# The order of two steps in every slot of a fused attention block, on ScalarE and VectorE, with shifted places in its tables

## The chip, the cores and the metric

The kernel runs on one core of a Trainium2 chip. Its time is the device time of one execution in microseconds (us), of which three runs were taken; one more view, the profile, comes from one of these executions. The engines are TensorE (PE in the rows, its weight loads PEld), VectorE (DVE), ScalarE (ACT), GpSimd (POOL) and SyncE (SP), which issues all loads and stores here. Each engine runs its own list of instructions in order; between engines they wait on semaphores.

## What is computed

Two layers on x of 8 batches x 512 rows x 256 columns. The first is a small adapter: down to 64 columns, gelu, an expert matrix chosen for each batch, up to 256, plus the residual, and a layer norm. The second is an attention block with 16 heads of 16 columns, a bias of 512 x 512 for each head and a mask, and a feed-forward part of 1024 columns:

```python
x = _ln(src) * (1.0 + scale) + shift
q, k, v = x @ Wq + bq, x @ Wk + bk, x @ Wv + bv      # each split into 16 heads of 16
scores = einsum('bhqd,bhkd->bhqk', q / math.sqrt(HEAD_DIM), k)
scores = scores + attention_bias
scores = jnp.where(src_mask, -jnp.inf, scores)
probs = jax.nn.softmax(scores, axis=-1)
x = x + (einsum('bhqk,bhkd->bhqd', probs, v) @ Wo + bo)
h = _ln(x) * g2 + beta2
return x + _gelu2(h @ W1 + b1) @ W2 + b2
```

## The kernel before

The 4096 rows are cut into 16 chunks of 256 rows. The program is a pipeline of 17 iterations (the loop of `each_iteration`), each of 32 slots. Iteration i does the attention of chunk i, the normalization and the keys of chunk i + 2, the queries and values of chunk i + 1, the output projection and second norm of chunk i - 1 and the feed-forward part of chunk i - 2. In odd iterations that still have a batch to come it also does the adapter's down projection and its gelu (`adapter_gelu`), for which ScalarE loads a table of functions, and another one behind it. Iterations 2 to 13 have all of these stages; the first two have no feed-forward part, the last ones no norm and keys, and iteration 14 on use tables of their own (`mid_at`, `ffn_at`).

A slot t is half a head of the chunk: 128 queries against 512 keys. It has four steps on three engines, and move and turn belong to the slot four earlier (`LAG` is 4):

- score (line 806, TensorE): one matmul of 512 columns into one of two banks `sc`. It waits until find max of slot t - 2, which used that bank, is done.
- turn (line 813, TensorE): four transposes of the probabilities of slot t - 4 into one of two banks `tp`. It waits for soften of that slot, and until the move of the slot two before it has emptied the bank.
- find max (line 1338, VectorE): adds the score to the masked bias in `bias_s` and writes the row's maximum `mx`.
- soften (line 952, ScalarE): the exponential with the row's sum.
- move (line 958 on ScalarE, line 1345 on VectorE): copies the turned probabilities from `tp` to `pT`. Of the 32 moves of an iteration VectorE makes 11 (`DVE_MOVES`), ScalarE 21.

GpSimd subtracts the mask from the bias of each head, and SyncE loads the bias eight heads ahead.

All other work is placed by hand in tables: a number such as 10.3 is a place in the iteration, slot 10 at its third part. `each_slot` calls the steps of t, then a first function, the steps of t + 0.3, a second function, and the steps of t + 0.6. On TensorE the first is score and the second turn. The steps that the change and the prediction speak of: the feed-forward matmuls `w1` (lines 716 and 718, into bank `lc`), each pair of which waits until the gate before has emptied `lc`; `tanh` (line 918, ScalarE) and `gate` (line 1297, VectorE) behind them; the key projection `k` (line 582, into bank `lb`), which waits for the copy `xT1` (line 843, ScalarE) of the transposed rows and for the queries' last correction; on ScalarE the rounding of queries and keys (`q` and `k`, lines 852, 856, 864 and 869), on VectorE their corrections (lines 1152, 1157, 1165 and 1171); `m2` (line 1089 at place 10.6), the second half of the modulation; `st0` and `mv0` (lines 1077 and 1084), a norm's statistics; `widen` (line 938, ScalarE), which spreads the inverse sums; and `hT` (line 910, ScalarE). DVE instructions of find max come with a second one that reads out the maximum, soften's with one that reads the sum.

Of the kernel before, what the change touches and what calls it, by code (L numbers as in the profile page):

```python
# [29 lines left out]
LAG = 4  # L30
# [10 lines left out]

PE_AT = dict(up=0.3, v=(1.0, 2.0), q=(8.6, 10.0), xt1=12.6, k=(15.6, 16.3), down=(24.3, 25.3),
             pv=((14.0, 15.0), (22.0, 23.0), (30.0, 31.0), (6.0, 7.0)), spread=(23.3, 7.3))
ACT_AT = dict(q=(11.0, 12.3), widen=(18.3, 2.3), spread=(24.6, 8.0), k=(17.0, 18.0), xT1=14.0, gelu=26.6)
DVE_AT = dict(x1=1.6, st0=2.3, mv0=2.6, v=3.0, n1=4.0, n2=6.3, st1=7.0, mv1=7.6, m1=8.3, m2=10.6, q=(11.6, 13.0),
              k=(17.6, 18.6), recip=(17.6, 1.6), ctx=(25.3, 9.3))
SP_AT = dict(tail=1.0, x=3.0, q=13.6, stack=(17.0, 19.0, 26.0), mask=12.0, mod=12.3, xt=27.0, k=19.6,  # L50
             keys=(20.3, 22.0, 27.0))
POOL_AT = dict(rs0=6, rs1=8, xs=10, mask=16, rs2=16)
MID = dict(wo=(21.0, 21.6), x2=22.6, copy=23.0, st2=23.6, mv2=24.3, hn=27.0, ht=28.6)
FFN = dict(hT=30.0, w1=(3.0, 4.0, 8.0, 9.0, 13.0, 13.6, 17.6, 18.3), tanh=(5.0, 9.6, 14.3, 19.0),
           gate=(6.0, 10.3, 15.3, 19.6), w2=(19.0, 20.0, 23.6, 24.6, 25.6, 26.0, 27.0, 28.0), out=29.6, store=31.0)
GATE = 1.702 / 2
LAST = NCH
# [25 lines left out]
def ffn_at(f):  # L83

    at, i = dict(FFN, hT=FFN["hT"] - TI), f + 2
    if f == NCH - 3:
# [21 lines left out]
def wait(eng, sem, value):  # L108

    if value <= 0:  # L110
        return
    eng.wait_ge(sem, value)


def apart(eng):

    eng.nop(nofuse=True)


def on_act(n):  # L120

    return n % TI not in DVE_MOVES
# [7 lines left out]
def head_of(hh):  # L130

    return 8 * (hh // 8) + 2 * (hh % GH) + hh // GH % 2
# [8 lines left out]
def each_slot(i, t, steps, first, second):  # L141

    steps(float(t), round(float(TI * i + t), 1))
    first()
    steps(round(t + 0.3, 1), round(TI * i + t + 0.3, 1))
    second()
    steps(round(t + 0.6, 1), round(TI * i + t + 0.6, 1))


def build(nc, x, x_t, t_tok, e_tok, bias, mask, downT, upT, up_b, experts, gamma, beta,  # L150
# [16 lines left out]
    with ExitStack() as ctx:  # L167
        def sb(name, shape, dt=F32):
            return ctx.enter_context(nc.sbuf_tensor(name, shape, dt))
# [42 lines left out]
        xT1 = [sb(f"xT1{n}", [P, CT, CH]) for n in range(2)]  # L212
# [20 lines left out]
        hT = sb("hT", [P, CT, CH])  # L233
# [318 lines left out]
        def _(pe):  # L552
# [117 lines left out]
            def body(i, attn, prev, nxt, pre, qv, down):  # L670
                a, c = i + 2, i + 1
                AT = PE_AT

# [158 lines left out]
        def _(act):  # L832
# [57 lines left out]
            def body(i, attn, prev, nxt, pre, qv, down):  # L890
                a, c = i + 2, i + 1
                AT = ACT_AT

# [52 lines left out]
                def soften(t):  # L946
                    hh, j = t // 2, t % 2
                    act.wait_ge(s["smax"], TI * i + t + 1)
                    if t % (TI // 2) == 0:
                        wait(act, s["d_recip"], 2 * (i - 1) + t // (TI // 2) + 1)  # L950
                    tile = bias_s[:, (H * i + hh) % NB, j, :]
                    act.activation(tile, tile, ACT.Exp, bias=mx[:, t:t + 1], scale=-1.0,  # L952
                                   accum_out=sums[:, j, head_of(hh):head_of(hh) + 1]).then_inc(s["probs"], 1)

                def move(n):
                    act.wait_ge(s["pt_ready"], n + 1)
                    wait(act, s["pv_done"], n // TG - 1)
                    act.copy(pT[n // TG % 2][:, n // 2 % GH, :, (n % 2) * P:(n % 2 + 1) * P],  # L958
                             tp[n % 2][:, :].rearrange("p (k q) -> p k q", k=KT)).then_inc(s["copied_a"], 1)

                for t in range(TI):
                    n = TI * i + t - LAG
                    each_slot(i, t, steps, lambda: move(n) if (attn if t >= LAG else prev) and on_act(n) else None,
                              lambda: soften(t) if attn else None)

            each_iteration(body)


        @block.vector
        def _(dve):  # L970
# [270 lines left out]
            def body(i, attn, prev, nxt, pre, qv, down):  # L1241
# [90 lines left out]
                def find_max(t):  # L1332
                    n = H * i + t // 2
                    dve.wait_ge(s["sc_ready"], TI * i + t + 1)
                    dve.wait_ge(s["masked"], n + 1)
                    apart(dve)
                    tile = bias_s[:, n % NB, t % 2, :]
                    dve.tensor_tensor_reduce(out=tile, in0=sc[t % 2][:, :], in1=tile, scale=1.0, scalar=BIG,  # L1338
                                             op0=ALU.add, op1=ALU.min, accum_out=mx[:, t:t + 1]
                                             ).then_inc(s["smax"], 1)  # L1340

                def move(n):
                    dve.wait_ge(s["pt_ready"], n + 1)
                    wait(dve, s["pv_done"], n // TG - 1)
                    dve.tensor_copy(pT[n // TG % 2][:, n // 2 % GH, :, (n % 2) * P:(n % 2 + 1) * P],  # L1345
                                    tp[n % 2][:, :].rearrange("p (k q) -> p k q", k=KT)).then_inc(s["copied_v"], 1)

                for t in range(TI):
                    n = TI * i + t - LAG
                    each_slot(i, t, steps, lambda: move(n) if (attn if t >= LAG else prev) and not on_act(n) else None,  # L1350
                              lambda: find_max(t) if attn else None)

            each_iteration(body)


# [61 lines left out]
```

## Time and profile before

| | |
|---|---|
| median of three runs | 1006.18 us (1001.26 to 1006.79) |
| the profiled execution's own time | 1006.79 us |
| its span, from the first to the last instruction | 1004.9 us |
| TensorE busy | 917.4 us, 91% |
| weight loads busy | 664.1 us, 66% |
| VectorE busy | 712.9 us, 71% |
| ScalarE busy | 708.7 us, 71% |
| GpSimd busy | 685.0 us, 68% |
| mean granted clock of TensorE | 0.971 |

The shares are means over the whole span, with its start and its end. What an engine costs the kernel at one place is read from that place: from its instructions in order of time, and from what ended the idle time in front of them.

### The profile page before, as it was taken

Reading aid. Unit: us, or ns where it says so; the run is one execution under the profiler, and the core shown is the slowest. Engines: PE = TensorE matmul, PEld = TensorE weight load, DVE = VectorE, ACT = ScalarE, POOL = GpSimd, SP = SyncE. Lnnn points to the kernel's source line nnn. Section 1 sums busy time; section 2 is a strip of 40 time slices with the busy share of each in tenths; the row PEclk is TensorE's granted clock in tenths of the full one; section 3 lists DMA queues with packets and bytes.
Section 4 is the critical chain, followed back from the end, with each engine's and each line's share of the span. In section 5 each row is a group of like instructions: output and inputs, shape, how many; then the busy total and the mean of one; then the engine's idle time right before and its main releaser. Section 6 shows DMA issues by size and latency. Waiting matters only on the chain. (4 is left out here: it accounts for less than half of the span.)

```text
span 1004.9 us, 20949 instructions
## 1 busy us (share of the span) xinstructions
PE 917.4 (91%) x6621; PEld 664.1 (66%) x6621; DVE 712.9 (71%) x1911; ACT 708.7 (71%) x1675; POOL 685.0 (68%) x391
## 2 busy tenths in 40 slices
PE   4566888899999999999999999999999999999977
PEld 1334555677676776777776776777777777677755
DVE  5846787677687876777687876777677877675541
ACT  2236888678697777778697777778697777767541
POOL 2427995878677876878677875978677877775500
PEclk8778999999999999999999999999999999999998
DMA  5299979676897669766887669776876669664200
GB/s 165 78 246 331 288 231 255 202 217 201 235 270 215 209 204 266 217 208 196 243 260 214 210 206 266 221 211 195 244 237 210 198 203 274 209 183 145 74 11 11
DMA packets 147950, 207.42 MB, mean 206 GB/s; under 512 B 14385, under 2 KB 62322, under 8 KB 147842
## 3 DMA queue, kind: packets, MB, share of 16 engines
q1 hardware_dynamic: 147842, 206.09, 69.4%
q8 instruction: 55, 0.90, 0.4%
q14 instruction: 53, 0.43, 0.1%
HBM read 185.05 MB, written 20.99 MB: 205 GB/s over the span
## 5 line engine op out<-in xcount | busy, mean ns | idle before, releaser
L490 POOL TENSOR_TENSOR bias_s<-mask_f,bias_s 128x1024 f32<-128x1024 f32 x256 | 603.0, 2370 | 193.2 <-DMA bias_s<-in_bias 192.5
L952 ACT ACTIVATE bias_s<-bias_s,mx 128x512 f32<-128x512 f32 x512 | 370.8, 724 | 189.4 <-DVE mx L1338 186.0
L1338 DVE CUSTOM_DVE_ANT_0 bias_s<-sc,bias_s 128x512 f32<-128x512 f32 x512 | 345.3, 681 | 73.3 <-PE sc L806 69.2
L813 PE MATMUL tp<-ident,bias_s 128*128 128x128 f32 x2048 | 309.2, 274 | 5.6 <-ACT pT L958 3.7
L813 PEld LDWEIGHTS tp<-ident,bias_s 128*128 128x128 f32 x2048 | 253.0, 141 | 80.3 <-issue 11.7
L806 PE MATMUL sc<-stk,stq 128*128 128x512 bf16 x512 | 196.5, 384 | 40.6 <-DVE mx L1338 38.5
L958 ACT COPY pT<-tp 128x512 f32<-128x512 f32 x336 | 193.9, 577 | 35.6 <-PE tp L813 34.3
L1345 DVE COPY pT<-tp 128x512 f32<-128x512 f32 x176 | 121.4, 690 | 93.3 <-PE tp L813 93.3
L772 PE MATMUL pv<-pT,v_all 128*32 128x256 f32 x2048 | 136.8, 385 | 0.1
L735 PE MATMUL la<-w_s,act_s 128*128 128x256 f32 x512 | 128.3, 380 | 0.5 <-DVE act_s L1297 0.5
L718 PE MATMUL lc<-hT,w_s 128*128 128x256 f32 x464 | 122.6, 388 | 0.0
L806 PEld LDWEIGHTS sc<-stk,stq 128*128 128x128 bf16 x512 | 49.9, 97 | 109.1 <-DVE mx L1338 53.7
L952 ACT ACTIVATION_READ_ACCUMULATOR bias_s<-bias_s,mx 128x1 f32 x512 | 97.2, 190 | 0.0
L735 PEld LDWEIGHTS la<-w_s,act_s 128*128 128x128 f32 x512 | 89.2, 190 | 9.1 <-DVE act_s L1297 0.7
L718 PEld LDWEIGHTS lc<-hT,w_s 128*128 128x128 f32 x464 | 81.3, 195 | 11.3 <-issue 0.5
L772 PEld LDWEIGHTS pv<-pT,v_all 128*32 128x32 f32 x2048 | 53.7, 109 | 48.2 <-issue 20.9
L500 POOL TENSOR_SCALAR rs<-mv 128x2 f32<-128x2 f32 x48 | 9.2, 191 | 85.3 <-DVE mv L1084 82.8
L1297 DVE SCALAR_TENSOR_TENSOR act_s<-th,lc 128x512 f32<-128x512 f32 x57 | 38.9, 683 | 30.4 <-ACT th L918 30.4
L1338 DVE DVE_READ_ACCUMULATOR2_ANT mx<- 128x1 f32 x512 | 42.4, 83 | 0.0
L501 POOL TENSOR_TENSOR rs<-rs,powc 128x2 f32<-128x2 f32 x48 | 33.4, 696 | 4.0
L716 PE MATMUL lc<-b1sel,b1p 128*128 128x256 bf16 x116 | 32.2, 278 | 3.2 <-ACT hT L910 3.2
L918 ACT ACTIVATE th<-lc 128x512 f32<-128x512 f32 x57 | 33.7, 590 | 0.0
(188 smaller groups left out, 844.3 us busy)
## 6 DMA issues: line engine op xcount, KB each, us to landing
bias_s<-in_bias SPq DMA_DIRECT2D x256, 512.0 KB, 4.3
stq<-q_parts SPq DMA_DIRECT2D x128, 96.0 KB, 3.7
stk<-k_parts SPq DMA_DIRECT2D x128, 96.0 KB, 3.9
k_parts<-kb SPq DMA_DIRECT2D x32, 192.0 KB, 2.3
q_parts<-qb SPq DMA_DIRECT2D x32, 192.0 KB, 2.4
xT<-in_x_t SPq DMA_DIRECT2D x8, 512.0 KB, 6.4
k_parts<-kb SPq DMA_DIRECT2D x32, 128.0 KB, 2.2
stq<-q_parts SPq DMA_DIRECT2D x64, 64.0 KB, 4.0
```

The costliest lines, as they stand in the source:

```text
L490: pool.tensor_tensor(tile, mask_f[:, :, :], tile, ALU.subtract).then_inc(s["masked"], 1)
L718: last = pe.matmul(h, w1_s[:, ct, ft * P:(ft + 1) * P], hT[:, ct, :], start=False, stop=(ct == CT - 1))
L735: last = pe.matmul(rows, act_s[:, ft, j * P:(j + 1) * P], w2_s[:, ft, :], start=False, stop=(ft == FT - 1))
L772: last = pe.matmul(pv[32 * h:32 * h + 32, 0:CH], v[:, kt, col:col + 2 * HD], pT[gi % 2][:, h, kt, :], start=(g % 2 == 0 and kt == 0), stop ...
L806: pe.matmul(sc[t % 2][:, :].rearrange("p (e k) -> p e k", e=2), stq[:, hh, j * P:(j + 1) * P], stk[:, :, hh, :], start=True, stop=True).th ...
L813: last = pe.transpose(tp[n % 2][:, kt * P:(kt + 1) * P], bias_s[:, n // 2 % NB, n % 2, kt * P:(kt + 1) * P], ident[:, :])
L918: act.activation(tanh_of(f, p), w1_bank(f, p)[:, :], ACT.Tanh, scale=GATE).then_inc(s["a_th"], 1)
L952: act.activation(tile, tile, ACT.Exp, bias=mx[:, t:t + 1], scale=-1.0, accum_out=sums[:, j, head_of(hh):head_of(hh) + 1]).then_inc(s["prob ...
L958: act.copy(pT[n // TG % 2][:, n // 2 % GH, :, (n % 2) * P:(n % 2 + 1) * P], tp[n % 2][:, :].rearrange("p (k q) -> p k q", k=KT)).then_inc( ...
L1297: dve.scalar_tensor_tensor(out=act_s[:, 2 * p:2 * p + 2, :].rearrange("p c n -> p (c n)"), in0=tanh_of(f, p), scalar=1.0, in1=w1_bank(f, p ...
L1338: dve.tensor_tensor_reduce(out=tile, in0=sc[t % 2][:, :], in1=tile, scale=1.0, scalar=BIG, op0=ALU.add, op1=ALU.min, accum_out=mx[:, t:t + ...
L1345: dve.tensor_copy(pT[n // TG % 2][:, n // 2 % GH, :, (n % 2) * P:(n % 2 + 1) * P], tp[n % 2][:, :].rearrange("p (k q) -> p k q", k=KT)).th ...
```

## The change

The two functions that ScalarE and VectorE hand to `each_slot` change places: soften and find max of slot t are now the first, the move of slot t - 4 the second. A step whose place ends in .3 thereby falls on the other side of both. In the tables the key projection goes from 15.6 and 16.3 to 15.3 and 16.0 on TensorE, its rounding on ScalarE from 17.0 and 18.0 to 16.6 and 17.6, the first correction on VectorE from 17.6 to 17.3; four of the eight feed-forward matmul steps go 0.3 to 0.7 of a slot forward.

```diff
--- before.py
+++ after.py
@@ -41,17 +41,16 @@
 
 
 
-
-PE_AT = dict(up=0.3, v=(1.0, 2.0), q=(8.6, 10.0), xt1=12.6, k=(15.6, 16.3), down=(24.3, 25.3),
+PE_AT = dict(up=0.3, v=(1.0, 2.0), q=(8.6, 10.0), xt1=12.6, k=(15.3, 16.0), down=(24.3, 25.3),
              pv=((14.0, 15.0), (22.0, 23.0), (30.0, 31.0), (6.0, 7.0)), spread=(23.3, 7.3))
-ACT_AT = dict(q=(11.0, 12.3), widen=(18.3, 2.3), spread=(24.6, 8.0), k=(17.0, 18.0), xT1=14.0, gelu=26.6)
+ACT_AT = dict(q=(11.0, 12.3), widen=(18.3, 2.3), spread=(24.6, 8.0), k=(16.6, 17.6), xT1=14.0, gelu=26.6)
 DVE_AT = dict(x1=1.6, st0=2.3, mv0=2.6, v=3.0, n1=4.0, n2=6.3, st1=7.0, mv1=7.6, m1=8.3, m2=10.6, q=(11.6, 13.0),
-              k=(17.6, 18.6), recip=(17.6, 1.6), ctx=(25.3, 9.3))
+              k=(17.3, 18.6), recip=(17.6, 1.6), ctx=(25.3, 9.3))
 SP_AT = dict(tail=1.0, x=3.0, q=13.6, stack=(17.0, 19.0, 26.0), mask=12.0, mod=12.3, xt=27.0, k=19.6,
              keys=(20.3, 22.0, 27.0))
 POOL_AT = dict(rs0=6, rs1=8, xs=10, mask=16, rs2=16)
 MID = dict(wo=(21.0, 21.6), x2=22.6, copy=23.0, st2=23.6, mv2=24.3, hn=27.0, ht=28.6)
-FFN = dict(hT=30.0, w1=(3.0, 4.0, 8.0, 9.0, 13.0, 13.6, 17.6, 18.3), tanh=(5.0, 9.6, 14.3, 19.0),
+FFN = dict(hT=30.0, w1=(3.0, 4.0, 8.0, 9.0, 12.3, 13.0, 17.0, 18.0), tanh=(5.0, 9.6, 14.3, 19.0),
            gate=(6.0, 10.3, 15.3, 19.6), w2=(19.0, 20.0, 23.6, 24.6, 25.6, 26.0, 27.0, 28.0), out=29.6, store=31.0)
 GATE = 1.702 / 2
 LAST = NCH
@@ -960,8 +959,8 @@
 
                 for t in range(TI):
                     n = TI * i + t - LAG
-                    each_slot(i, t, steps, lambda: move(n) if (attn if t >= LAG else prev) and on_act(n) else None,
-                              lambda: soften(t) if attn else None)
+                    each_slot(i, t, steps, lambda: soften(t) if attn else None,
+                              lambda: move(n) if (attn if t >= LAG else prev) and on_act(n) else None)
 
             each_iteration(body)
 
@@ -1347,8 +1346,8 @@
 
                 for t in range(TI):
                     n = TI * i + t - LAG
-                    each_slot(i, t, steps, lambda: move(n) if (attn if t >= LAG else prev) and not on_act(n) else None,
-                              lambda: find_max(t) if attn else None)
+                    each_slot(i, t, steps, lambda: find_max(t) if attn else None,
+                              lambda: move(n) if (attn if t >= LAG else prev) and not on_act(n) else None)
 
             each_iteration(body)
```

Line numbers behind line 44 are one lower in the changed kernel. ScalarE in iteration 4, from soften of slot 9 to the copy of `xT` at place 14.0, before:

```order
L952 ACTIVATE bias_s,sums<-bias_s,mx 128x512
L918 ACTIVATE th<-lc 128x512
L958 COPY pT<-tp 128x4x128
L952 ACTIVATE bias_s,sums<-bias_s,mx 128x512
L852 ACTIVATE qb<-lb,nbq 128x256 x2
L958 COPY pT<-tp 128x4x128
L952 ACTIVATE bias_s,sums<-bias_s,mx 128x512
L856 CAST qb<-lb 128x512
L952 ACTIVATE bias_s,sums<-bias_s,mx 128x512
L958 COPY pT<-tp 128x4x128
L952 ACTIVATE bias_s,sums<-bias_s,mx 128x512
L843 COPY xT<-la 128x512
```

and now, from move 5, which stands directly behind soften 9, to the same copy:

```order
L957 COPY pT<-tp 128x4x128
L917 ACTIVATE th<-lc 128x512
L951 ACTIVATE bias_s,sums<-bias_s,mx 128x512
L957 COPY pT<-tp 128x4x128
L851 ACTIVATE qb<-lb,nbq 128x256 x2
L951 ACTIVATE bias_s,sums<-bias_s,mx 128x512
L957 COPY pT<-tp 128x4x128
L951 ACTIVATE bias_s,sums<-bias_s,mx 128x512
L855 CAST qb<-lb 128x512
L951 ACTIVATE bias_s,sums<-bias_s,mx 128x512
L957 COPY pT<-tp 128x4x128
L842 COPY xT<-la 128x512
```

Between soften 9 and the tanh there is now move 5, and the cast of the queries (line 856, now 855) stands behind soften 12 and no longer in front of it.

TensorE in the same iteration, from score 12 to score 13, before:

```order
L806 MATMUL sc<-stk,stq 128x512
L813 MATMUL tp<-ident,bias_s 128x128 x4
L556 MATMUL la<-ident,xm 128x128 x4
L716 MATMUL lc<-b1sel,b1p 128x256
L718 MATMUL lc<-hT,w_s 128x256 x2
L806 MATMUL sc<-stk,stq 128x512
```

and now:

```order
L805 MATMUL sc<-stk,stq 128x512
L715 MATMUL lc<-b1sel,b1p 128x256
L717 MATMUL lc<-hT,w_s 128x256 x2
L812 MATMUL tp<-ident,bias_s 128x128 x4
L555 MATMUL la<-ident,xm 128x128 x4
L715 MATMUL lc<-b1sel,b1p 128x256
L717 MATMUL lc<-hT,w_s 128x256 x2
L805 MATMUL sc<-stk,stq 128x512
```

The feed-forward step of 13.0 (lines 716 and 718) stands between score 12 and turn 8, and that of 13.6 in front of score 13.

ScalarE in the same iteration, from soften of slot 17 to the tanh of place 19.0, before (row 1 is move 12):

```order
L958 COPY pT<-tp 128x4x128
L952 ACTIVATE bias_s,sums<-bias_s,mx 128x512
L864 ACTIVATE kb<-lb,vec 128x256 x2
L952 ACTIVATE bias_s,sums<-bias_s,mx 128x512
L869 CAST kb<-lb 128x512
L958 COPY pT<-tp 128x4x128
L938 COPY rwide<-rinv 128x256
L952 ACTIVATE bias_s,sums<-bias_s,mx 128x512
L918 ACTIVATE th<-lc 128x512
```

and now, from move 12 as well:

```order
L957 COPY pT<-tp 128x4x128
L863 ACTIVATE kb<-lb,vec 128x256 x2
L951 ACTIVATE bias_s,sums<-bias_s,mx 128x512
L868 CAST kb<-lb 128x512
L951 ACTIVATE bias_s,sums<-bias_s,mx 128x512
L937 COPY rwide<-rinv 128x256
L957 COPY pT<-tp 128x4x128
L917 ACTIVATE th<-lc 128x512
```

The rounding of the keys (line 864, now 863) stands directly behind move 12, and move 14 (the last COPY of `tp`) behind soften 18 and the widening.

## Rows read from the trace of the kernel before

**Rows 1.** Busy time by stretch, iterations 6 and 7: stretch, its length, each engine's busy us (instructions), clock, DMA share, GB/s

```profile
397.06:452.23 55.17, 54.13 (x413) 40.54 (x411) 42.94 (x115) 42.99 (x105) 44.78 (x25) 1.00 0.73 226
452.23:509.71 57.48, 56.44 (x417) 40.77 (x414) 42.93 (x115) 45.34 (x106) 40.29 (x24) 1.00 0.80 225
```

**Rows 2.** Order of time, TensorE, iteration 6: start, us, engine, line, operation, out<-in, count, [idle before <- releaser]

```profile
412.73 0.38 PE L806 MATMUL sc<-stk,stq 128*128 128x512 bf16 x1
...
414.24 0.38 PE L806 MATMUL sc<-stk,stq 128*128 128x512 bf16 x1
...
414.90 0.38 PE L806 MATMUL sc<-stk,stq 128*128 128x512 bf16 x1
415.11 0.60 PE L813 MATMUL tp<-ident,bias_s 128*128 128x128 f32 x4
416.75 0.39 PE L806 MATMUL sc<-stk,stq 128*128 128x512 bf16 x1 [1.04 <-DVE mx L1338]
...
424.15 1.03 PE L582 MATMUL lb<-xT,wk_s 128*128 128x256 f32 x4
...
432.28 0.38 PE L806 MATMUL sc<-stk,stq 128*128 128x512 bf16 x1
```

**Rows 3.** Order of time, VectorE, slots 9 to 13 of iteration 6

```profile
413.28 0.69 DVE L1338 CUSTOM_DVE_ANT_0 bias_s<-sc,bias_s 128x512 f32<-128x512 f32 x1 [1.03 <-PE sc L806]
...
415.39 0.69 DVE L1297 SCALAR_TENSOR_TENSOR act_s<-th,lc 128x512 f32<-128x512 f32 x1 [1.41 <-ACT th L918]
416.00 0.68 DVE L1338 CUSTOM_DVE_ANT_0 bias_s<-sc,bias_s 128x512 f32<-128x512 f32 x1
...
416.61 0.87 DVE L1089 SCALAR_TENSOR_TENSOR xm<-la,rs,mod 128x256 f32<-128x256 f32 x2
417.39 0.68 DVE L1338 CUSTOM_DVE_ANT_0 bias_s<-sc,bias_s 128x512 f32<-128x512 f32 x1
...
420.29 0.69 DVE L1157 TENSOR_TENSOR qb<-lb,qb 128x512 bf16<-128x512 f32 x1
420.89 0.68 DVE L1338 CUSTOM_DVE_ANT_0 bias_s<-sc,bias_s 128x512 f32<-128x512 f32 x1
```

**Rows 4.** Order of time, ScalarE, the same slots

```profile
413.58 0.58 ACT L958 COPY pT<-tp 128x512 f32<-128x512 f32 x1 [0.81 <-PE tp L813]
414.06 0.73 ACT L952 ACTIVATE bias_s<-bias_s,mx 128x512 f32<-128x512 f32 x1
...
414.78 0.58 ACT L918 ACTIVATE th<-lc 128x512 f32<-128x512 f32 x1
...
416.73 0.72 ACT L952 ACTIVATE bias_s<-bias_s,mx 128x512 f32<-128x512 f32 x1 [0.89 <-DVE mx L1338]
...
422.34 0.56 ACT L843 COPY xT<-la 128x512 f32<-128x512 f32 x1
```

**Rows 5.** Order of time, TensorE and VectorE, slots 2 to 5 of iteration 6

```profile
400.96 0.38 PE L806 MATMUL sc<-stk,stq 128*128 128x512 bf16 x1
...
405.08 0.60 PE L813 MATMUL tp<-ident,bias_s 128*128 128x128 f32 x4
...
401.37 0.73 DVE L1077 BATCH_NORM_STATS2 st<-la 128x6 f32<-128x256 f32 x2
402.02 0.67 DVE L1338 CUSTOM_DVE_ANT_0 bias_s<-sc,bias_s 128x512 f32<-128x512 f32 x1
...
403.35 0.68 DVE L1338 CUSTOM_DVE_ANT_0 bias_s<-sc,bias_s 128x512 f32<-128x512 f32 x1
```

**Rows 6.** Order of time, ScalarE, rounding of keys and widening, iteration 6

```profile
428.19 0.82 ACT L864 ACTIVATE kb<-lb,vec 128x256 bf16<-128x256 f32 x2
...
430.91 0.42 ACT L938 COPY rwide<-rinv 128x256 f32<-128x256 f32 x1
```

**Rows 7.** Order of time, ScalarE's move and TensorE's turn, end of iteration 7

```profile
509.90 0.57 ACT L958 COPY pT<-tp 128x512 f32<-128x512 f32 x1
...
510.79 0.60 PE L813 MATMUL tp<-ident,bias_s 128*128 128x128 f32 x4
```

## The prediction

> **What bounds the kernel now.** I read the busy time by stretches first, then TensorE's rows of one iteration, then what VectorE and ScalarE did in TensorE's one gap, and last the program's order, before and after, to see who stands behind whom. An iteration is 32 slots; slot t issues score t and turn t-4 on TensorE, "find max" t on VectorE, "soften" t on ScalarE, and move t-4 on one of the last two (from ScalarE in slots 0 to 11, 13, 16, 18, 20, 22, 23, 25, 26 and 30).
>
> In iteration 6 TensorE is busy for 54.13 of 55.17 us, in iteration 7 for 56.44 of 57.48 (2.3 us more, for the adapter of the next batch) [rows 1]; idle time is 1.04 us in each. The reader is to see in these two rows that nothing but TensorE's own instructions and one gap fill an iteration, at the full clock (1.00, the 2.4 GHz level). VectorE and ScalarE are busy for 43 us of 55, so they have room on average, and what counts is who waits for whom at one place.
>
> The gap lies between score 11 and score 12 [rows 2]. A slot with nothing but score and turn takes 0.66 us (414.24 to 414.90), 0.21 of it for the score, so a turn takes 0.45. Turn 7, begun at 415.11, is over at 415.56, and score 12 begins at 416.75: 1.19 us later. The program lets it wait for find max 10, whose bank it overwrites. VectorE's rows say why that is late [rows 3]: VectorE had been idle for 1.41 us in front of the gate (line 1297, place 10.3), which stands in the program ahead of find max 10 and waits for a tanh on ScalarE. The tanh stood behind move 5 and soften 9 [rows 4].
>
> **The change, part by part.** The swap of the two calls takes move t-4 from before to behind soften t, and from before to behind find max t. It also carries every step with a .3 in its place to the other side of one of them. No instruction is added or removed, no DMA is moved, and TensorE's instructions only change order. So the sum is one of waits. I price each place as a chain of links, each the distance of two starts in the rows:
>
> - score to find max 0.55 (412.73 to 413.28, across [rows 2, 3]); find max to the next on VectorE 0.61 (416.00 to 416.61); find max to soften 0.73 (416.00 to 416.73, across [rows 3, 4]).
> - soften to the next on ScalarE 0.72, a move to the next 0.48 [rows 4]; tanh to the gate 0.61; a step of two halves on VectorE 0.78 (416.61 to 417.39).
> - end of a result to TensorE 0.07 (find max 10 starts at 416.00, is 0.68 long, score 12 starts at 416.75).
>
> What the swap gains: find max 10 no longer stands behind the gate, so the wait of 1.19 us at score 12 goes, and VectorE follows TensorE's own order (score, then turn). What it costs: turn t-2 overwrites the bank that move t-4 empties. Before, a move on ScalarE could begin as soon as its turn was done. Now it has score, find max, soften and move in front of it, 0.55 + 0.73 + 0.72 + 0.58 + 0.07 = 2.65 us from score t, and TensorE reaches turn t-2 after two slots and 0.21 us. Two slots are worth 1.3 to 4 us, so it bites where short slots stand together or where something lengthens the chain. Four places:
>
> *A, turn 1 in slot 5.* Score 2 is at 400.96 [rows 5]; find max 2 can start at 401.51. Before, between the starts of find max 2 and find max 3 lay 1.33 us; now the two statistics of place 2.3 (0.65, 401.37 to 402.02) come between as well, so find max 3 starts at 403.49. Soften 3 at 404.22, the move of slot 3 at 404.94, its end 405.52, turn 1 at 405.59. TensorE would be there at 405.08: a wait of 0.51 us where there was none.
>
> *B, slots 9 to 15.* Here the chain runs, in the new order, score 9, find max 9 (0.55), soften 9 (0.73), move 5 (0.72), tanh (0.48), gate (0.61), modulate (0.61), find max 11 (0.78), query correction (0.61), find max 12 (0.78), soften 12 (0.73), query cast (0.72), second correction (0.61), find max 13 (0.60 [rows 3]), soften 13 (0.73), move 9 (0.72), copy of xT (0.48), its 0.56 and 0.07 until the key projection may start: 11.09 us. Before, TensorE took from score 9 at 412.73 to the key projection at 424.15 [rows 2] 11.42 us with the gap in it; in the new order turn 11 (0.45) stands behind that projection's first half, which leaves 10.97. So the stall of 1.19 us is removed and what takes its place is 0.12 us longer: a wait for move 5 at turn 7, one for the gate at the feed-forward matmul moved to 12.3, and above all one for xT at 15.3. Net +0.12 us.
>
> *C, turn 16 in slot 20.* From score 16: find max 0.55, soften 0.73, move 12 0.72, then 0.48 to the key rounding of 0.82 [rows 6], the key correction on VectorE 0.78, move 13 0.61, find max 18, soften 18 0.73, widening 0.72, its 0.42 [rows 6], move 14 0.58, 0.07: 7.21 us, with the small reciprocal in between left out. TensorE: from score 15 (424.15 less 0.66, 423.49) to score 20 at 432.28 [rows 2] it is 8.79 us of work, of which score 0.21, two key halves of 0.86 (1.03 long, 0.17 of it under the next as 0.60 is for a turn of 0.45) and a turn now lie before score 16, 2.38 in all. That leaves 6.41, and 0.21 to turn 16: 6.62. A wait of 0.59 us.
>
> *D, turn 28 after an adapter iteration.* ScalarE comes out of two table loads late: the move of slot 30 starts at 509.90, is 0.57 long, and turn 28 starts at 510.79 [rows 7] with 0.32 us to spare. Now soften 30 goes ahead of it (0.72) and one move goes ahead of the table load (0.48): its end is 511.67, turn 28 at 511.74, a wait of 0.95 us.
>
> The sum: A, B and C, 0.51 + 0.12 + 0.59 = 1.22 us, in the 12 iterations 2 to 13 that have every stage: 14.6 us. D in the 6 iterations with an adapter: 5.7 us. The first two and the last two iterations have fewer steps, and no row here shows them in this order. The nearest rows bound them by 4 x 1.22 = 5 us above and, if only gaps of 1.19 went, by 5 us below; the iterations without feed-forward have shorter slots, where the 2.65 us chain bites more, so I take +3. In all +23 us on the profiled execution's 1006.8 us (1.9 more than its span): 1030. That execution is 0.6 us above the median of the three runs, which changes nothing.
>
> The other edits of the tables are in these terms: keys at 15.3 and 16.0 bring the xT wait forward by one turn, w1 at 12.3 meets the gate, keys at 16.6 and 17.6 keep their neighbours. VectorE's own moves go behind find max too: 0.55 + 0.61 + 0.69 + 0.07 = 1.92 us from score t, which only two of the shortest slots would show, and none of those stand where VectorE moves. GpSimd and SyncE keep their order.
>
> **A rule of the skill against the row.** TensorE's records fill 54.13 of 55.17 us, its weight loads 40.54 [rows 1], 73%. The Trainium skill (Perfetto Trace Analysis, Identifying the Most-Contended Engine) calls matmul busy time a poor measure, since pipelined matmuls look busy, and asks for the weight loads' share. By that rule a quarter of an iteration would be slack, the waits A, C and D would vanish in it, and the time would be the first rival's. Against it stands that TensorE's idle time is the same 1.04 us in two iterations whose weight-load shares differ (73% and 71%).
>
> **The rivals.**
> 1. *The new waits are hidden, only the gap goes.* For it: VectorE and ScalarE are idle for 12 us of an iteration [rows 1], and a chain of 17 links that is each 0.05 us shorter takes 0.9 us off B. Against it: A, C and D have no gap from which to take. 13 iterations (2 to 14) x 1.19 = 15.5 us less: 991.
> 2. *Only B as reckoned, A, C and D caught up.* TensorE is late after each wait, and the others could use that. 12 x 0.12 = 1.4, and nothing at the ends: 1008, no change by the bound below.
> 3. *Much slower, from the ends.* In the first two iterations chain C is the same 7.21 us, but without feed-forward matmuls TensorE has only four slots of 0.66 us and 0.21, 2.85 us, between score 16 and turn 16. The wait would be 4.4 us in place of 0.59, 2 x 3.8 = 7.6 us more, unless TensorE waits there already. With as much again for half of that in the last two iterations, 4 us: 1042.
>
> **How the numbers follow.** A measurement here can tell 0.5%, some 5 us, from no change. The forecast, 1018 to 1040 by its own range (some 0.25 us per place and iteration either way), has 0.74; rival 3 has 0.09, rival 2 0.07, rival 1 0.10. Slower by over 0.5% takes the forecast, rival 3 and 0.01 of rival 2's upper side: 0.84. Faster is rival 1's 0.10, and 0.06 is left for no change. The range that leaves out two in ten goes from rival 2 to rival 3: 1008 to 1042.
>
> **What would show it.** In the profile after, the wait of score 12 for line 1338's find max should be gone or under 0.3 us. In its place TensorE should wait for ScalarE's move at turns 1, 7 and 16, for VectorE's gate at the matmul of place 12.3, and for the xT copy at the key projection; iterations should take about 56.4 us, and about 59.7 with an adapter. Were iterations 54 us long, links or the order would be wrong and rival 1 right. Were B's wait there but A's and C's not, it would be rival 2.

## The result and the profile after

The changed kernel takes 1039.42 us (median of 6 runs, 1038.23 to 1043.36), the kernel before 1004.93 us in the same session (1001.26 to 1006.79): a ratio of 1.035, 95% interval 1.0325 to 1.0376. The forecast was 1030 us, in a range of 1008 to 1042. The profiled execution of the changed kernel took 1044.28 us (span 1042.4), just above the highest of its six runs; the one of before 1006.79, the highest of its own. What follows explains the 37.5 us between these two; the medians are 34.5 us apart, and where the 3 us between the two differences lie was not measured.

The busy time and two groups of the page (line, engine, operation, count, busy, mean ns, idle time before them and what ended it):

```profile
PE 935.6 (90%) x6621; PEld 663.3 (64%) x6621; DVE 720.7 (69%) x1911; ACT 707.6 (68%) x1675; POOL 685.7 (66%) x391
L812 PE MATMUL tp<-ident,bias_s 128*128 128x128 f32 x2048 | 314.7, 277 | 41.9 <-ACT pT L957 38.4
L805 PE MATMUL sc<-stk,stq 128*128 128x512 bf16 x512 | 198.0, 387 | 11.5 <-DVE mx L1337 9.4
```

VectorE and ScalarE are about as busy as before (712.9 and 708.7 us). TensorE's records take 18 us longer for the same work; 8 of them lie in the first three iterations below, and most of the rest are the ends of matmuls behind which TensorE waits, which no next matmul covers. It now waits at the turn (line 812), not at the score. The waits of TensorE by what ended them (total us, times, longest), after and then before:

```profile
PE tp L812 <- ACT pT L957: 38.4, 67, 1.3
PE sc L805 <- DVE mx L1337: 9.4, 4, 6.7
PE lb L581 <- ACT xT L842: 8.9, 15, 1.0
PE lc L715 <- DVE act_s L1296: 4.3, 14, 0.5
```

```profile
PE sc L806 <- DVE mx L1338: 38.5, 33, 9.9
PE tp L813 <- ACT pT L958: 3.7, 8, 0.9
```

The score's 33 waits for find max have become 4, all in iteration 0, and the turn's 8 waits for ScalarE's move have become 67. Waits for xT and for the gate are new. The three kinds of new waits are those that the prediction named. Now the same stretches as in [rows 1], iterations 6 and 7 after the change, and the first three iterations, which [rows 1] did not hold (stretch, length, busy us and instructions of PE, PEld, DVE, ACT, POOL, clock, DMA share, GB/s):

```profile
416.30:474.20 57.90, 54.97 (x413) 40.16 (x411) 43.37 (x116) 44.05 (x108) 44.71 (x25) 1.00 0.70 217
474.20:533.40 59.20, 57.07 (x416) 40.45 (x414) 43.46 (x116) 43.99 (x103) 40.48 (x24) 1.00 0.74 218
59.90:123.60 63.70, 43.83 (x275) 28.02 (x276) 36.22 (x100) 35.57 (x88) 43.77 (x23) 0.83 0.88 267
123.60:181.50 57.90, 48.30 (x343) 30.39 (x341) 39.84 (x110) 41.36 (x97) 42.45 (x24) 0.91 0.74 222
181.50:239.90 58.40, 54.97 (x412) 40.17 (x410) 43.47 (x116) 44.49 (x110) 43.42 (x25) 1.00 0.73 217
```

and the first three of the kernel before:

```profile
59.90:117.40 57.50, 39.14 (x274) 26.13 (x275) 35.91 (x99) 35.75 (x87) 41.60 (x23) 0.87 1.00 304
117.40:166.80 49.40, 43.80 (x343) 28.57 (x342) 39.38 (x110) 41.05 (x98) 42.13 (x24) 1.00 0.79 236
166.80:226.90 60.10, 56.11 (x412) 41.58 (x410) 43.02 (x115) 44.05 (x108) 46.98 (x26) 0.97 0.76 223
```

Iteration 7 grew from 57.48 to 59.23 us (between the starts of score 0), iteration 6 from 55.17 to 57.92. Iterations 3 to 13 all grew like one of these: eleven times 1.75 us, and 0.99 more in the five even ones, 4 to 12, which hold the wait behind the adapter: 24.2 us. The first three iterations make 180.0 us in place of 167.0, so 13.0 more. The rest is 0.3: iteration 14 is 0.35 us shorter, the stretch from there to the last score 2.40 longer, and what stands behind the last score 1.71 shorter. That is the whole of the 37.5.

Where the 1.75 us sit is seen in TensorE's rows of iteration 6, in order of time. They answer to [rows 2, 5]:

```profile
425.08 0.38 PE L805 MATMUL sc<-stk,stq 128*128 128x512 bf16 x1
426.10 0.63 PE L812 MATMUL tp<-ident,bias_s 128*128 128x128 f32 x4 [0.64 <-ACT pT L957]
...
433.77 0.38 PE L805 MATMUL sc<-stk,stq 128*128 128x512 bf16 x1
...
435.94 0.38 PE L805 MATMUL sc<-stk,stq 128*128 128x512 bf16 x1
436.49 0.63 PE L812 MATMUL tp<-ident,bias_s 128*128 128x128 f32 x4 [0.17 <-ACT pT L957]
436.95 0.38 PE L805 MATMUL sc<-stk,stq 128*128 128x512 bf16 x1
437.62 0.28 PE L715 MATMUL lc<-b1sel,b1p 128*128 128x256 bf16 x1 [0.29 <-DVE act_s L1296]
...
443.96 0.39 PE L805 MATMUL sc<-stk,stq 128*128 128x512 bf16 x1
444.86 1.13 PE L581 MATMUL lb<-xT,wk_s 128*128 128x256 f32 x4 [0.51 <-ACT xT L842]
...
447.13 0.38 PE L805 MATMUL sc<-stk,stq 128*128 128x512 bf16 x1
...
453.53 0.38 PE L805 MATMUL sc<-stk,stq 128*128 128x512 bf16 x1
454.44 0.63 PE L812 MATMUL tp<-ident,bias_s 128*128 128x128 f32 x4 [0.53 <-ACT pT L957]
```

A step that waits costs more than the idle time in brackets, since a score that does not have to wait is followed by the next step 0.21 us after its start, under its own tail. Turn 1 began at 426.10 where 425.29 was possible: 0.81. By the length of the slot against the same slot before, A costs 0.83 us (slot 5, 2.58 in place of 1.75) and C 0.72 (slot 20, 2.24 in place of 1.52). B has three delays, 0.36 us at turn 7, 0.45 at the matmul of place 12.3 and 0.77 at the key projection. The old gap is gone there and matmuls have moved, so that slots 11 to 18 together take 16.08 us in place of 15.86: 0.22 net. The sum is 1.77, which the two iterations show as 1.75.

### The profile page after: what moved, and what is told of

It reads as the page before. It is cut to its first block, busy times and chain, and to the rows that moved or that the text cites. A ratio compares the mean times of both kernels' runs of the same rounds, so it can differ in the third digit from the quotient of the medians.

```text
span 1042.4 us, 20949 instructions
## 1 busy us (share of the span) xinstructions
PE 935.6 (90%) x6621; PEld 663.3 (64%) x6621; DVE 720.7 (69%) x1911; ACT 707.6 (68%) x1675; POOL 685.7 (66%) x391
## 4 chain that ended last, share of the span: by engine, by line
PE 51%; issue 16%; DVE 13%; ACT 11%; POOL 6%; DMA 1%; SPq 0%; DVEq 0%; ACTq 0%; POOLq 0%
PE tp L812 12%; PE pv L771 8%; PE la L734 7%; PE sc L805 6%; PE lc L717 6%; POOL bias_s L489 5%; DVE bias_s L1337 4%; PE lb L581 4%; ACT bias_s L951 3%; ACT pT L957 3%; PE lb L751 3%; DMA bias_s<-in_bias 1%; DVE st L1076 1%; DVE xm L1088 1%; PE lb L597 1%
## 5 line engine op out<-in xcount | busy, mean ns | idle before, releaser
L812 PE MATMUL tp<-ident,bias_s 128*128 128x128 f32 x2048 | 314.7, 277 | 41.9 <-ACT pT L957 38.4
L957 ACT COPY pT<-tp 128x512 f32<-128x512 f32 x336 | 191.1, 569 | 0.5 <-PE tp L812 0.5
L581 PE MATMUL lb<-xT,wk_s 128*128 128x256 f32 x120 | 34.0, 410 | 8.9 <-ACT xT L842 8.9
```

Of the source, the lines that this page charges most:

```text
L581: last = pe.matmul(bank[:, mt * CH:(mt + 1) * CH], w[:, ct, mt * P:(mt + 1) * P], xT1[c % 2][:, ct, :], start=(ct == 0), stop=(ct == CT - 1))
L812: last = pe.transpose(tp[n % 2][:, kt * P:(kt + 1) * P], bias_s[:, n // 2 % NB, n % 2, kt * P:(kt + 1) * P], ident[:, :])
```

## The experiments

Each is an edit of one of the two kernels, timed against the kernel before in the same session. "Iterations" are those of the steady part, an even and an odd one.

**The two engines apart.** The change swaps the order on VectorE and on ScalarE. From the kernel before, the first run swaps VectorE alone:

```diff
-lambda: move(n) if (attn if t >= LAG else prev) and not on_act(n) else None,
-lambda: find_max(t) if attn else None)
+lambda: find_max(t) if attn else None,
+lambda: move(n) if (attn if t >= LAG else prev) and not on_act(n) else None)
```

> Only VectorE's half of the swap, with the tables of before: find max ahead of VectorE's own moves, ScalarE's list unchanged. Theory (the cost is the chain score, find max, soften, move on ScalarE): no wait A, C or D, since ScalarE's moves don't stand behind soften, and the gap of 1.19 us at score 12 goes; about 0.5 us of it comes back as a wait of the row transposes at place 12.6 for the modulation, which still follows tanh and gate. So 0.7 us less in each of some 13 iterations: -9 us, ratio 0.991 (0.986 to 0.996). Rival (VectorE's later moves cost as much as ScalarE's): waits at turns in slots 14 to 31, ratio 1.01 or more.

Measured: 992.04 us, ratio 0.9867 (0.9838 to 0.9895). Iterations 54.6 and 56.9 us. VectorE's half of the change is a gain of 13 us: find max no longer stands behind a move or the gate of its slot. TensorE is idle for 0.37 us in iteration 6 (busy for 54.23 of 54.60), where it was 1.04.

The second run swaps ScalarE alone:

```diff
-lambda: move(n) if (attn if t >= LAG else prev) and on_act(n) else None,
-lambda: soften(t) if attn else None)
+lambda: soften(t) if attn else None,
+lambda: move(n) if (attn if t >= LAG else prev) and on_act(n) else None)
```

> Only ScalarE's half of the swap, with the tables of before: soften ahead of ScalarE's moves, VectorE's list unchanged. Theory: A (0.4 us), D (0.95 us after adapter iterations) and B stand as in the changed kernel; B is longer, since find max 10 and move 8 now lie in its chain too (11.1 + 1.2 us against 10.05 us of TensorE's work, in place of the 1.37 us of gaps before), C is nearly gone (the key correction does not wait behind a move). About +1.3 us per full iteration, 16, D 6, the first two iterations 8: +30 us, ratio 1.02 to 1.035. Rival (the two halves share the cost): ratio about 1.01.

Measured: 1063.51 us, ratio 1.0576 (1.0546 to 1.0605), more than expected. Its waits of TensorE:

```profile
PE tp L813 <- ACT pT L958: 43.8, 72, 1.3
PE sc L806 <- DVE mx L1338: 32.1, 26, 8.0
```

The turns' new waits are all there, and of the score's waits for find max 26 of the 33 of before as well. With find max still behind the gate the new waits do not replace the old one, they come on top of it; I had reckoned that they would partly overlap. Iterations are 59.0 and 60.2 us, 3.8 and 2.7 more than before, where some 2.3 and 1.3 were reckoned; slots 11 and 12 alone take 1.5 more. Iteration 8 takes another 1.2 us, and slot 12 shows why. Here is the stretch from score 12 to score 13, in iterations 6 and 8:

```profile
440.85:444.13 3.28, 2.26 (x14) 1.79 (x15) 2.58 (x7) 3.18 (x8) 2.47 (x2) 1.00 0.65 202
560.03:564.74 4.71, 3.69 (x14) 3.04 (x15) 3.41 (x9) 3.74 (x9) 3.96 (x4) 0.64 0.52 141
```

In both, score 12 has waited 1.12 us and the turn behind it waits 1.02. In iteration 8 the same 14 records then take 3.69 us in place of 2.26, at a granted clock of 0.64. The same waits brought the lower clock once and not the other time.

**The tables apart.** From the changed kernel, both calls back in the order of before, and only the numbers of the tables left changed:

> Only the tables' edits, without the swap on either engine. Theory (the swap makes the loss): the gap at score 12 stays at 1.2 us, the feed-forward matmul at 12.3 covers the 0.18 us wait for the modulation, the key projection at 15.3 comes just after its copy of xT: ratio 0.998 (0.995 to 1.001). Rival (the tables' places are what costs): ratio 1.01 or more, with waits at the key projection and at place 12.3.

Measured: 1016.15 us, ratio 1.0119 (1.0077 to 1.0162): slower, where neutral or a small gain was expected. The rival had the time, but its waits at the key projection and at place 12.3 are not there in the steady part. Iterations 55.9 and 58.2, 0.72 more each. Most of that stands on VectorE, before score 19 on TensorE:

```profile
436.80 0.88 DVE L1164 SCALAR_TENSOR_TENSOR lb<-lb,vec,kb 128x256 f32<-128x256 f32 x2 [0.81 <-ACT kb L863]
437.59 0.68 DVE L1337 CUSTOM_DVE_ANT_0 bias_s<-sc,bias_s 128x512 f32<-128x512 f32 x1
```

```profile
438.34 0.39 PE L805 MATMUL sc<-stk,stq 128*128 128x512 bf16 x1 [0.47 <-DVE mx L1337]
```

The key correction, now at 17.3, waits for ScalarE's rounding for 0.81 us with find max 17 behind it, and score 19 waits for that. Slot 18 takes 2.27 us with this wait in it and 1.62 in the changed kernel, which has the same matmuls there.

The other way round, both swaps and the tables of before:

> Both halves of the swap with the tables of before. Theory: A 0.8 us as in the changed kernel; B's chain of 11.1 us now ends at a key projection that TensorE reaches 0.45 us later (turn 11 ahead of it), so 0.4 us less; C 0.2 us instead of 0.7, since VectorE's move 13 no longer lies in its chain. So about 0.9 us less per full iteration than the changed kernel, +25 us against before: ratio 1.022 (1.015 to 1.028). Rival (the tables are fitted to the swap and help it): ratio 1.04 or more.

Measured: 1025.30 us, ratio 1.0188 (1.0154 to 1.0222). Iterations 57.2 and 58.5; A is 0.83 us, D 0.97, B 0.19 net (slots 11 to 18), and C is gone. So 20 us of the loss come from the swap, and the tables add 14. The halves of the swap do not simply add: ScalarE's costs 58 us alone and 33 on top of VectorE's (992 to 1025).

**Which numbers of the tables.** From the changed kernel, the first key correction alone back behind find max 17:

```diff
-              k=(17.3, 18.6), recip=(17.6, 1.6), ctx=(25.3, 9.3))
+              k=(17.6, 18.6), recip=(17.6, 1.6), ctx=(25.3, 9.3))
```

> The changed kernel with one number back: the first key correction on VectorE at 17.6 again, behind move 13, and no longer at 17.3. Theory: find max 18 stands behind the correction and move 13, and takes C's chain with it; I expect no change or a small one, since both orders put correction and move ahead of find max 18, unless move 13 can run while VectorE waits for the rounding: then C (0.72 us) loses the 0.61 us of the move, -7 us against the changed kernel, ratio 1.027 (1.024 to 1.031). Rival (C is made by the key projection's place on TensorE): 1.033 or more.

Measured: 1028.36 us, ratio 1.0236 (1.0209 to 1.0264). Iterations 57.35 and 58.68; C falls from 0.72 to 0.16 us. Iterations 0 and 1 fall by 3.0 and 5.0 us, to which I come below.

From the changed kernel, the feed-forward matmuls alone back:

```diff
-FFN = dict(hT=30.0, w1=(3.0, 4.0, 8.0, 9.0, 12.3, 13.0, 17.0, 18.0), tanh=(5.0, 9.6, 14.3, 19.0),
+FFN = dict(hT=30.0, w1=(3.0, 4.0, 8.0, 9.0, 13.0, 13.6, 17.6, 18.3), tanh=(5.0, 9.6, 14.3, 19.0),
```

> The changed kernel with the feed-forward matmuls back at their places of before (13.0, 13.6, 17.6, 18.3). Theory: slots 9 to 15 last as long as the chain from score 9 to the key projection (11.09 us), wherever the matmuls stand in them; the wait for the gate of 0.29 us goes into the wait for xT, which grows from 0.51 to some 0.8. C keeps its content too. Iterations stay at 57.9 and 59.2 us within 0.1, time 1034 to 1043, ratio 1.030 to 1.038. Rival: moving the feed-forward matmuls forward is what keeps the order of before's tables 3 us above the run with only the key correction moved back (1025 against 1028): then iterations are 57.6 and 58.9 and the time is 1036 or less; or it hid something, and they are over 58.1.

Measured: 1038.08 us, ratio 1.0353 (1.0328 to 1.0379), iterations 57.90 and 59.22, unchanged to 0.02 us; only iterations 0 and 1 are shorter, by 3.3 us together, on which more below. The waits moved within slots 11 to 15 and their sum stayed: 0.83 us of idle time now stand at turn 8. The key projection starts 11.17 us after score 9, in the changed kernel 11.09: the order of the matmuls between them hardly matters.

**The wait at turn 1 (A).** Two attempts to shorten its chain, both from the changed kernel. The first gives move 31 to VectorE and move 8 to ScalarE:

```diff
-DVE_MOVES = (8, 10, 11, 13, 15, 17, 20, 23, 24, 25, 27)
+DVE_MOVES = (10, 11, 13, 15, 17, 20, 23, 24, 25, 27, 31)
```

> The changed kernel, with the move of slot 3 (number 31) given to VectorE and the move of slot 12 (number 8) to ScalarE in its place; nothing else. Theory: wait A (0.83 us at turn 1 in each iteration) is the chain find max 3, soften 3, move on ScalarE; without soften in front of that move it goes, or leaves under 0.1 us, in 14 iterations: -10 to -12 us against the changed kernel, some 1.029 us ratio 1.024 against before (1.020 to 1.028). Rival (slot 5 waits for the late find max 3 itself, or TensorE's loss is moved to the next wait): no more than 3 us of it comes back, ratio 1.032 or more.

Measured: 1039.62 us, ratio 1.0349 (1.0323 to 1.0376): nothing gained; iterations 58.2 and 59.5. Slot 5 lost its wait but for 0.1 us, and slot 6 has one of 0.95 us (0.76 of it idle):

```profile
421.17 0.72 ACT L951 ACTIVATE bias_s<-bias_s,mx 128x512 f32<-128x512 f32 x1 [1.18 <-DVE mx L1337]
...
421.89 0.56 ACT L957 COPY pT<-tp 128x512 f32<-128x512 f32 x1
```

```profile
422.60 0.63 PE L812 MATMUL tp<-ident,bias_s 128*128 128x128 f32 x4 [0.76 <-ACT pT L957]
```

The next move on ScalarE stands behind the next soften, which waits for a find max that now has VectorE's move ahead of it. The rival of this run was right.

The second puts the values' correction, which stood ahead of find max 3, behind it:

```diff
-mv0=2.6, v=3.0, n1=4.0
+mv0=2.6, v=3.3, n1=4.0
```

> The changed kernel with the values' bias on VectorE at 3.3, behind find max 3, instead of 3.0 ahead of it. Theory: A's chain starts at find max 3, which comes 0.5 us earlier; A falls from 0.83 to about 0.3 us: -6 us against the changed kernel, ratio 1.029 (1.026 to 1.032). Rival (A is set by ScalarE's own queue, not by find max 3): no change, 1.033 or more.

Measured: 1033.93 us, ratio 1.0286 (1.0264 to 1.0308). A is 0.30 us at turn 1 and 0.24 in the slot behind, 0.29 less in all; iterations 57.6 and 58.9.

**A version that beats both.** VectorE's swap alone on the kernel before left TensorE waiting in slot 12 for the modulated rows `xm` (16.8 us in all, 12.9 of them once at the start). Their transposes go back by 0.7 of a slot:

```diff
-PE_AT = dict(up=0.3, v=(1.0, 2.0), q=(8.6, 10.0), xt1=12.6, k=(15.6, 16.3), down=(24.3, 25.3),
+PE_AT = dict(up=0.3, v=(1.0, 2.0), q=(8.6, 10.0), xt1=13.3, k=(15.6, 16.3), down=(24.3, 25.3),
```

> VectorE's half of the swap alone, with the tables of before but for the row transposes, which go from place 12.6 to 13.3 on TensorE. Theory: the one wait left there (0.6 us per iteration for the modulation) is covered by the feed-forward matmul and score 13 now ahead of it; iterations of 53.9 us with TensorE never idle, -7.5 us against VectorE's half alone, ratio 0.979 (0.976 to 0.983). Rival (the wait moves on to the copy of xT and the key projection): ratio 0.985 or more.

Measured: 985.95 us, ratio 0.981 (0.9789 to 0.9831), 53 us under the changed kernel. TensorE has 0.04 us of idle time in an iteration:

```profile
389.90:444.10 54.20, 54.16 (x413) 40.45 (x411) 43.10 (x116) 43.82 (x107) 44.69 (x25) 1.00 0.78 233
```

**The first iterations.** The changed kernel once more, with a second profile:

> The changed kernel once more, with a new profile. Theory: the 4.5 us that TensorE's records take longer in iteration 1 of its profile (48.30 us busy for 343 records, 43.80 before; granted clock 0.91 against 1.00) come from drops of the granted clock behind rows of waits, and are not in every execution. Then iterations 2 to 13 are again 57.9 and 59.2 us within 0.05, while the first two together vary between 113 and 122 us, and the time is 1036 to 1044. Rival: the drop belongs to the order of the kernel and is the same in each execution: iteration 1 is again 57.9 us within 0.3, at a clock of 0.91.

Measured: 1040.42 us, ratio 1.0367 (1.0339 to 1.0396). Iteration 1 of its profile:

```profile
122.90:180.80 57.90, 48.37 (x343) 30.42 (x341) 39.81 (x110) 41.34 (x97) 42.40 (x24) 0.91 0.76 219
```

The same length, the same busy time within 0.1 us and the same clock as in the first profile, so the drops of the clock are there in both executions, as the rival had it. The larger one, TensorE in slots 18 to 21 of iteration 1:

```profile
156.10 0.63 PE L812 MATMUL tp<-ident,bias_s 128*128 128x128 f32 x4 [1.02 <-ACT pT L957]
...
158.35 0.63 PE L812 MATMUL tp<-ident,bias_s 128*128 128x128 f32 x4 [1.41 <-DVE pT L1344]
...
160.69 1.09 PE L812 MATMUL tp<-ident,bias_s 128*128 128x128 f32 x4 [1.32 <-ACT pT L957]
161.57 1.91 PE L751 MATMUL lb<-wo_s,ctxn 128*128 128x256 f32 x4
```

Three turns in a row wait, 3.75 us together, the second of them for a move on VectorE. Behind the third a turn takes 1.09 us instead of 0.60 to 0.63, an output projection 1.91 us, where at full speed four matmuls of this size take 1.03 us [rows 2]: the granted clock had fallen from 2.4 to 1.2 GHz. The stretch from score 18 to score 22 of iteration 1, in the changed kernel, in the kernel before, and in the run with the key correction moved back:

```profile
154.69:167.45 12.76, 9.01 (x47) 5.71 (x45) 6.59 (x17) 7.70 (x19) 7.24 (x4) 0.73 0.74 227
143.79:151.51 7.72, 6.10 (x47) 3.80 (x44) 6.63 (x17) 6.87 (x18) 7.03 (x4) 1.00 0.94 273
148.45:157.79 9.34, 6.00 (x47) 3.91 (x45) 6.54 (x17) 7.70 (x19) 6.00 (x3) 1.00 0.94 275
```

The same 47 records of TensorE take 5.0 us longer than before: 2.9 of them are the records themselves at the lower clock, 2.1 are waits. With the correction behind move 13 again, the wait for VectorE's move is gone, those left are 1.02, 0.99 and 1.32 us, and the clock stays. The three turns' waits of 1.02, 1.41 and 1.32 us stand in iterations 0 and 1 of five runs (the changed kernel twice, move 31 given to VectorE, the values' correction later, the feed-forward matmuls back), the last one at 0.93 in one case, and in all ten places the clock fell.

A smaller drop in iteration 1 is less regular. In both profiles of the changed kernel waits of 0.98 and 1.02 us at the turns of slots 4 and 5 are followed by a turn of 1.05 to 1.09 us, and slots 5 to 7 take 7.17 us in the first. With the feed-forward matmuls back, and with the key correction back, the same two waits are followed by a turn of 0.63 us, and slots 5 to 7 take 5.61. What decides between the two is not shown; neither edit touches these slots.

The Trainium skill (TensorE: Matmul & The Clock Gate, HAM oscillation — how this bites in real kernels) describes a kernel in which waits between groups of matmuls bring the half clock back again and again. This trace agrees in that the clock fell behind waits, with 48.30 us of TensorE's time in iteration 1 against 43.80 before for the same 343 records; it did not fall behind each of them.

## Why the prediction came out as it did

The sign was right, and so was the mechanism of the steady part: the waits stand where they were named. The time was 9.4 us above the forecast, in the upper part of its range, as A and C were priced too low and the first iterations held a cost that no term had. By its own steps:

*The wait removed* (1.19 us at score 12): it went, as forecast. The swap on VectorE alone shows it: a gain of 13 us. It left slots 11 and 12 with 0.36 and 0.45 us of other delays, which belong to B.

*A*, forecast 0.51, measured 0.83 us: mis-sized. Here are VectorE from find max 2 to find max 3, in answer to [rows 5], and ScalarE's soften and move behind it:

```profile
421.73 0.69 DVE L1337 CUSTOM_DVE_ANT_0 bias_s<-sc,bias_s 128x512 f32<-128x512 f32 x1
...
422.34 0.76 DVE L1076 BATCH_NORM_STATS2 st<-la 128x6 f32<-128x256 f32 x2
423.20 0.25 DVE L1083 BATCH_NORM_AGGREGATE mv<-st 128x2 f32<-128x6 f32 x2
423.37 0.66 DVE L1179 TENSOR_TENSOR v_all<-lb,bv_r 128x512 f32<-128x512 f32 x1
423.94 0.68 DVE L1337 CUSTOM_DVE_ANT_0 bias_s<-sc,bias_s 128x512 f32<-128x512 f32 x1
```

```profile
424.67 0.72 ACT L951 ACTIVATE bias_s<-bias_s,mx 128x512 f32<-128x512 f32 x1 [0.61 <-DVE mx L1337]
...
425.39 0.56 ACT L957 COPY pT<-tp 128x512 f32<-128x512 f32 x1
```

Find max 2 to find max 3 takes 2.21 us, and I had 1.33 + 0.65 = 1.98. The statistics of place 2.3 and their summary at 2.6 used to have find max 2 between them; now the summary follows directly and starts 0.10 us after the end of the statistics that it reads, 0.86 after their start, where 0.65 was reckoned. The two links behind that, 0.73 and 0.72, are as forecast, and turn 1 starts 0.15 us after the move's end (425.95 to 426.10), not 0.07. 0.23 + 0.08 is the whole miss.

*B*, forecast 11.09 us for the chain of 17 links from score 9 to the key projection: 444.86 less 433.77 is 11.09. The net price was 0.12; the rows give 0.10 more, because the projection's halves, having waited, are 0.97 us apart (444.86 to the turn at 445.83) instead of 0.87. The three waits stand where they were named.

*C*, forecast a chain of 7.21 us against 6.62 of TensorE's work, a wait of 0.59: 454.44 less 447.13 is 7.31, TensorE was free at 453.74, 6.61 after score 16, and the delay is 0.72 by the slot's length. The 0.10 are again mostly the start behind the move's end. The run with the key correction moved back shows the link through VectorE: 0.16 us is left of the 0.72. Where the prediction said that "the other edits of the tables are in these terms" it saw the wait but not its size: it counted one place's 0.59 us, and this one number costs 11 us between the medians, with the first two iterations. The tables' numbers alone, without the swap, cost 11 us as well, for which the prediction had no term. Its "keep their neighbours" for the keys' rounding does not hold either: the rounding now stands directly behind move 12.

*D*, forecast 0.95 us after an adapter iteration, measured 0.99 in the five even iterations 4 to 12; in iteration 8 turn 28 starts at 535.47 with 0.80 us of idle time before it. The prediction had it in the wrong iteration. Turn 28 of an adapter iteration is issued in slot 0 of the next one, so by its own terms the even ones would take 57.3 us (55.17 + 1.22 + 0.95) and the odd ones 58.7, not 56.4 and 59.7; measured are 57.9 and 59.2. The sum is the same.

*The steady part together*: in iterations 3 to 13 the forecast's terms make 11 x 1.22 + 5 x 0.95 = 18.2 us, the trace has 24.2. That is 6.0 us of the miss of 14 on the profiled execution.

*The ends*: this is the step that failed. The forecast had 3 us for them, and 2.2 for iteration 2 (A, B, C and D once); the first three iterations cost 13.0, and all that follows iteration 13 costs 0.3. TensorE's idle time in the first three rose by 4.95 us (32.9 from 27.95, by the stretches above), its busy time by 8.05, at the same count of instructions but for one. The idle part is a chain with few matmuls beside it, what rival 3 described: it put 4.4 us at turn 16, and the trace has 3.75 us in the three turns of slots 18 to 20, one of them behind a move of VectorE, where the prediction said that none of VectorE's would show. As TensorE had waits in iteration 1 before as well, the net is less. The busy part no term of the sum held: behind such waits the lower clock came, and the matmuls then took nearly twice as long. With the key correction moved back iteration 1 is 5.0 us shorter, 4.6 of them TensorE's busy time (43.69 against 48.30), at a clock of 1.00. 3.4 of the 5.0 lie in slots 18 to 21, where the edit took a wait away, and 1.6 in slots 5 to 7, where it did not: that part may be luck. At the end, the stretch from iteration 15's start to the last score took 2.40 us longer and what follows 1.71 less, where rival 3 had 4 us and the forecast a share of its 3. What brings the two profiled executions of this kernel some 3 to 5 us above its medians was not measured.

*The rivals.* The new waits were not hidden (rival 1: 991), and A, C and D were not caught up (rival 2: 1008); after each wait TensorE's next steps run at their usual distances until the next one. Rival 3's time of 1042 was nearer than the forecast's, but partly by luck: its long wait in the first two iterations was there, the lower clock that cost as much was not in it, and its 4 us at the end were not there.

*The rule weighed*: the Trainium skill (Perfetto Trace Analysis, Identifying the Most-Contended Engine) judges TensorE's headroom, that is its distance to the roofline, by the arithmetic rate and the share of its weight loads, here 73% of an iteration. The prediction read that share as room in which a wait would vanish, and no such room came to light. The best version brought an iteration to 54.2 us with 54.16 of TensorE's records in it and 40.45 of weight loads, 75%: what it won was the idle time of about 1 us that [rows 1] show. Of the added waits A, C and D none was absorbed.

## What to carry to other kernels

Swapping two steps on two engines is two changes: here VectorE's half gains 13 us and ScalarE's, alone, loses 58. In this kernel the step that reads the newest result belongs first on the engine that feeds the bottleneck's next step (find max), and the copy that frees a bank first on the engine where it needs nothing newer (ScalarE's move): a copy placed behind a step with a younger input inherits that input's whole chain. Where a program fills and waits of about 1 us come close together, ask for two prices, the wait itself and the matmuls behind it at the lower clock; here the second was 2.9 of 5.0 us. And a number in a table of places is an edit of its own: one of them costs 11 us here.

## What the hardware showed that I had not expected

- TensorE's clock fell within a running pipeline, behind three waits of 0.9 to 1.4 us in a row, in all ten places that had them, while the waits of up to 0.8 us spread over iterations 6 and 7 left it at 1.00. The sum of waits does not tell: iteration 1 has 9.1 us of them with the key correction moved back, at a clock of 1.00, and 9.5 in the changed kernel, at 0.91.
- Two waits in a row, of 1.12 us at score 12 and 1.02 at the turn behind it, stood in iterations 6 and 8 of the run with ScalarE's half alone; the clock of the stretch behind was 1.00 in one and 0.64 in the other.
- On VectorE the summary of the statistics, which reads what the instruction directly before it wrote, started 0.09 to 0.11 us after that one's recorded end, in all 19 such pairs of the changed kernel. The values' correction behind it, which does not read its result, started 0.08 or 0.09 us before its end.
- A turn that had waited for a move on ScalarE started 0.14 or 0.15 us after the end of that copy, a score that had waited for find max mostly 0.07 us after its end.
